# Four images through attention and LSTM before the first gather, and value sums by pairs of heads

## The edit

All four attentions run first, then the LSTM of both pairs, then `prepare`, gathers and transforms; the second pair's LSTM alternates its two chains as the first does. The table of due units has new stages between the chunks of `prepare` 1 to 3. The statistics get a slot per image. Constants that were loaded again after buffers had been shared are loaded once. The value sums, which computed all four heads of a block against 128 output rows, now multiply two heads (18 rows: 8 values and one denominator, twice) with the exponentials of the same two, into four row offsets of 32. One VectorE copy of 384 columns per unit reads them, in place of four small copies per third of a unit on VectorE and ScalarE; the head-row products then pick the right rows. A fourth buffer holds exponentials.

```diff
-JOINT = (False, True)
+JOINT = (False, False)
 ...
-    stages = ((2 * (6 + 3 * NU) + W + PREP_POINTS, 0),
-              (6 + 3 * NU, 47), (PREP_POINTS, 55),
-              (6 + 3 * NU, 101), (W, 130), (PREP_POINTS, 138),
-              (REST[0], 138 + REST[0]), (NT + 1, 153), (NT + 1, 156), (TABLE_POINTS, 160), (2, 162), (REST[1], 162 + REST[1]), (2, 171),
-              (REST[2], 171 + REST[2]), (2, 196), (REST[3], 196 + REST[3]), (NT + 1, 230), (REST[4] - FLUSH, B * UNITS), (FLUSH, B * UNITS))
+    stages = [(B * (6 + 3 * NU) + 2 * W + PREP_POINTS, 0)]
+    for p in range(1, B):
+        stages.append((LEAD[p] + TABLE_POINTS, BEGIN[p]))
+        for m in range(NCH):
+            stages.append((2, CHUNK_AT[p][m]))
+            if m < NCH - 1:
+                stages.append((GAPS[p][m], CHUNK_AT[p][m] + GAPS[p][m]))
+        stages.append((REST[p], CHUNK_AT[p][-1] + REST[p]))
+        if p == 2:
+            stages += [(NT + 1, 153), (NT + 1, 156)]
+        if p == 3:
+            stages += [(NT + 1, 230), (58, B * UNITS), (FLUSH, B * UNITS)]
 ...
-REST = (13, 7, 23, 30, 58 + FLUSH)
-TABLES_BEFORE = (0, 0, 1, 2)
+LEAD = (0, 4, 0, 0)
+BEGIN = (0, 4, 80, 160)
+CHUNK_AT = ((), (6, 28, 52), (82, 100, 124), (162, 171, 196))
+GAPS = ((), (20, 22), (16, 22), (7, 23))
+REST = (0, 24, 26, 30, 58 + FLUSH)
+TABLES_BEFORE = (0, 0, 0, 0)
 ...
-            pt = sb("pt", [HKEYS, SLOTS, 2, 2, 2 * QS], where=a0)
+            pt = sb("pt", [HKEYS, PSLOTS, 2, 2, 2 * QS], where=a0)
 ...
-                def read_high(U, s):
-                    ...
-                    act.activation(sums_to(UU, 2, s), sums_of(2), ACT.Copy)
-                    act.activation(sums_to(UU, 3, s), sums_of(3), ACT.Copy).then_inc(high_read, 1)
 ...
-                def read_low(U, s):
-                    ...
-                    dve.tensor_copy(sums_to(UU, 0, s), sums_of(0))
-                    dve.tensor_copy(sums_to(UU, 1, s), sums_of(1)).then_inc(low_read, 1)
+                def read_sums(U):
+                    UU = NU * p + U
+                    dve.wait_ge(pv_done, NB * (UU + 1))
+                    if U >= J:
+                        dve.wait_ge(misc_done, NM * p + MISC_NUMBER["o", U // J - 1, 1] + 1)
+                    elif p > 0:
+                        dve.wait_ge(misc_done, NM * (p - 1) + MISC_NUMBER["o", NG - 1, 1] + 1)
+                    dve.tensor_copy(osb[:, U % J, :], pv_ps[:, 0:NB * QS]).then_inc(pv_read, 1)
 ...
                         for k in range(2):
-                            for j in range(J):
-                                mm = pe.matmul(misc_ps[C * j:C * (j + 1), N * k:N * (k + 1)], hrows[:, k, :],
-                                               osb[:, (NU * p + J * G + j) % OSLOTS, N * i:N * (i + 1)], start=True, stop=True)
+                            for slot in range(2):
+                                for j in range(J):
+                                    mm = pe.matmul(misc_ps[C * j:C * (j + 1), N * k:N * (k + 1)], hrows[:, i, k, slot, :],
+                                                   osb[:, j, :].rearrange("p (t s q) -> p s t q", s=2, q=QS)[:, slot],
+                                                   start=(slot == 0), stop=(slot == 1))
 ...
                 def sums(U, s):
                     UU = NU * p + U
                     G, j = U // J, U % J
+                    n = NB * UU + 2 * s
                     if s == 0:
                         pe.wait_ge(v_ready, 3 * (NG * p + G) + 3)
-                    wait(pe, low_read, 3 * UU + s)
-                    wait(pe, high_read, 3 * UU + s)
-                    for k in range(2):
-                        n = NB * UU + 2 * s + k
-                        pe.wait_ge(exp_done, n + 1)
-                        for chunk in range(2):
-                            mm = pe.matmul(pv_ps[:, 2 * P * k:2 * P * (k + 1)], values(G % 2, 2 * (2 * s + k) + chunk, j),
-                                           pt[:, n % SLOTS, :, chunk, :], start=(chunk == 0), stop=(chunk == 1))
-                        mm.then_inc(pv_done, 1)
+                        wait(pe, pv_read, UU)
+                    pe.wait_ge(exp_done, n + 2)
+                    for chunk in range(2):
+                        for k in range(2):
+                            for pair in range(2):
+                                at = C * (2 * k + pair)
+                                mm = pe.matmul(pv_ps[at:at + 2 * (D + 1), 2 * QS * s:2 * QS * (s + 1)],
+                                               v[:, G % 2, 2 * (2 * s + k) + chunk, j, 2 * pair:2 * pair + 2, :].rearrange("p h d -> p (h d)"),
+                                               pt[:, (n + k) % PSLOTS, pair, chunk, :], start=(chunk == 0), stop=(chunk == 1))
+                            if chunk == 1:
+                                mm.then_inc(pv_done, 1)
 ...
             attention(0)
             attention(1)
+            attention(2)
+            attention(3)
             lstm(0)
+            lstm(1)
             prepare(0)
-            attention(2)
+            points(LEAD[1])
             prepare(1)
-            attention(3)
-            lstm(1)
+            points(REST[1])
             prepare(2)
-            points(REST[0])
+            points(REST[2])
             transform(0)
             transform(1)
             prepare(3)
```

More of the change, by code:

```diff
@@ L1 @@
+import itertools
 from contextlib import ExitStack
@@ L36 @@
 SLOTS = 3
-OSLOTS = J + 1
-VROW = C * HEADS
-VTILES = NB * 2 * J // 3
+PSLOTS = 4
 K_TERMS = (slice(0, 3), slice(3, 5), slice(5, 6))
@@ L157 @@
 FLUSH = 8
-REST = (13, 7, 23, 30, 58 + FLUSH)
-TABLES_BEFORE = (0, 0, 1, 2)
-CLEARED = (1, 1, 2, 3)
-ATTENDED = (2, 3, 4, 4)
+LEAD = (0, 4, 0, 0)
[4 more added lines that the diff above has]
+TABLES_BEFORE = (0, 0, 0, 0)
+CLEARED = (1, 1, 1, 1)
+ATTENDED = (4, 4, 4, 4)
 DUE = due_units()
@@ L193, in network @@
         hmask = sb("hmask", [P, 2])
-        hrows = sb("hrows", [P, 2, C])
+        hrows = sb("hrows", [P, 2, 2, 2, C])
         wa = sb("wa", [P, 4 * HID], BF16)
@@ L206, in network @@
         std = sb("std", [P, 1])
[L207 to L210, removed]
+        mean = sb("mean", [P, B, 4])
+        rstd = sb("rstd", [P, B, 4])
+        shift = sb("shift", [P, B, 4])
+        stats = sb("stats", [P, B, 4, 6 * NADD])
         index = sb("index", [P, SLOTS2, CH, NTAP], I32)
@@ L302, in network @@
         pool_passed = sem("pool_passed")
+        pv_zero = sem("pv_zero")
         stats_done = sem("stats_done")
@@ L337, in network @@
         pv_done = sem("pv_done")
-        low_read = sem("low_read")
-        high_read = sem("high_read")
+        pv_read = sem("pv_read")
         sums_in_done = sem("sums_in_done")
@@ L496, in sequence_parts @@
             def sequence_parts(pair):
-                sp.wait_ge(x_added, 4 * NG * (pair + 1))
-                for dst, src in ((whh[:, :], w_hh), (wlin[:, :], w_lin)):
-                    sp.dma_start(dst, src).then_inc(steps_in, 16)
+                if pair == 0:
+                    sp.wait_ge(x_added, 2 * NG * B)
+                    for dst, src in ((whh[:, :], w_hh), (wlin[:, :], w_lin)):
+                        sp.dma_start(dst, src).then_inc(steps_in, 16)
                 for k, (first, last) in enumerate(CHUNKS):
@@ L512, in prepare @@
                 for a in range(2):
-                    sp.wait_ge(lin_added[a], W // LIN * (p // 2 + 1))
+                    sp.wait_ge(lin_added[a], 2 * (W // LIN))
                 wait(sp, tab_stored, 16 * len(TSTORES) * p)
                 sp.wait_ge(x_added, 2 * NG * ATTENDED[p])
-                sp.dma_start(base[:, :, :, :].rearrange("p m u n -> p (m u n)"), pix_base).then_inc(base_in, 16)
-                sp.dma_start(cw[:, :, :].rearrange("p t o -> p (t o)"), conv_w).then_inc(taps_in, 16)
+                if p == 0:
+                    sp.dma_start(base[:, :, :, :].rearrange("p m u n -> p (m u n)"), pix_base).then_inc(base_in, 16)
+                    sp.dma_start(cw[:, :, :].rearrange("p t o -> p (t o)"), conv_w).then_inc(taps_in, 16)
                 sp.dma_start(x[C:P, p, HALO - 1, :], x[0:P - C, p, HALO + R - 1, :]).then_inc(halo_in, 16)
@@ L603, in _ @@
                 act.dma_start(dst, src).then_inc(temps_in, 16)
-            for dst, src in ((hrows[:, :, :].rearrange("p k c -> p (k c)"), head_rows),
+            for dst, src in ((hrows[:, :, :, :, :].rearrange("p b k s c -> p (b k s c)"), head_rows),
                              (blin[:, :], b_lin), (wout[:, :, :].rearrange("p t o -> p (t o)"), out_w), (obias[:, :], out_bias)):
@@ L673, in exps @@
                     act.wait_ge(st_done, n + 1)
-                    wait(act, pv_done, n - SLOTS + 1)
-                    act.activation(pt[:, n % SLOTS].rearrange("p a c n -> p (a c n)"), st_ps[n % SLOTS][0:HKEYS, :],
+                    wait(act, pv_done, n - PSLOTS + 1)
+                    act.activation(pt[:, n % PSLOTS].rearrange("p a c n -> p (a c n)"), st_ps[n % SLOTS][0:HKEYS, :],
```

(71 more changed lines are left out.)

61 lines of the change are left out of this document (17 added, 44 removed).

## What the kernel has to compute

```python
x = x + attention(_gn(x))   # 8x8 blocks attend to 14x14 windows: 4 heads of 8 channels, 64 queries, 196 keys
x = x + lstm(_gn(x))        # along the 96 columns of each row, 32 -> hidden 128 -> 32
x = x + deformable(_gn(x))  # 9 taps at learnt offsets, four corners each, then a 3x3 convolution
x = x + transform(_gn(x))   # 8x8 blocks multiplied by a fixed matrix from both sides

# attention                                    # LSTM step
sim = jnp.einsum('bid,bjd->bij', q, k)         # g = xg + h @ W_hh.T ; i, f, gg, o = split(g)
attn = jax.nn.softmax(sim, axis=-1)            # c = sigmoid(f) * c + sigmoid(i) * tanh(gg)
out = jnp.einsum('bij,bjd->bid', attn, v)      # h = sigmoid(o) * tanh(c)

# deformable: x_off = m * sum over corners of g * xp_flat[:, qx * Wp + qy]
```

## Where the time went without the edit

| what | value |
|---|---|
| time, median of 3 runs | 5312.53 us (5302.81 to 5333.8) |
| the profiled execution's own time | 5296.02 us |
| its span in the profile | 5294.2 us |
| TensorE (PE) busy | 2500.4 us, 47% |
| VectorE (DVE) busy | 2204.6 us, 42% |
| ScalarE (ACT) busy | 1142.3 us, 22% |
| GpSimd (POOL) busy | 2582.9 us, 49% |
| gathers (L591), 2592 of them | 2569.5 us, 991 ns each |
| granted TensorE clock, mean | 0.686 |

### Its profile

The page is one execution under the profiler, slowest core; times in us unless marked ns, Lnnn a source line. Parts: engine busy times, 40 slices in busy tenths (PEclk is TensorE's granted clock), DMA queues, the critical chain, the costliest instruction groups (busy, mean ns, idle before and its releaser), DMA issues.

```text
span 5294.2 us, 43783 instructions
## 1 busy us (share of the span) xinstructions
PE 2500.4 (47%) x14728; PEld 2004.4 (38%) x14728; DVE 2204.6 (42%) x4420; ACT 1142.3 (22%) x2646; POOL 2582.9 (49%) x2614
## 2 busy tenths in 40 slices
PE   6979788835556454655546666213112110110112
PEld 4858678634444333544434444112111110110101
DVE  4747655544444354544444445414221322321322
ACT  4647554422222112322222222001000000000000
POOL 1000000056655555555544455666677577577574
PEclk9979999957666666766677788556555555555555
DMA  5424220133232124332122112113111111111111
GB/s 174 143 84 143 71 59 1 57 110 92 87 98 79 48 77 130 99 92 83 56 64 63 32 35 85 43 52 101 41 50 51 36 50 51 44 50 51 37 52 41
DMA packets 192226, 372.67 MB, mean 70 GB/s; under 512 B 59118, under 2 KB 88942, under 8 KB 191998
## 3 DMA queue, kind: packets, MB, share of 16 engines
q1 hardware_dynamic: 106676, 197.94, 12.1%
q0 software_dynamic: 82944, 170.04, 11.4%
q10 hardware_dynamic: 2384, 1.91, 0.1%
HBM read 264.46 MB, written 104.33 MB: 70 GB/s over the span
## 4 chain that ended last, share of the span: by engine, by line
another core or an unknown queue 35%; PE 21%; DVE 15%; issue 11%; POOL 8%; ACT 4%; DMA 0%; DVEq 0%; SPq 0%; ACTq 0%; POOLq 0%
POOL got L591 8%; PE bank L1453 6%; DVE got L904 3%; PE gates L1531 2%; PE gates L1560 2%; DVE mx L985 2%; DVE red L906 1%; PE bank L1642 1%; PE bank L1340 1%; PE gates L1418 1%; DVE samp L909 1%; PE bank L1395 1%; ACT sig L760 1%; PE bank L1381 1%
## 5 line engine op out<-in xcount | busy, mean ns | idle before, releaser
L591 POOL DMA_INDIRECT got<-sample_table,index x2592 | 2569.5, 991 | 2635.8 <-DVE index L1269 1004.4
L1340 PE MATMUL bank<-turned,wout 128*128 128x96 f32 x1728 | 324.6, 364 | 1303.0 <-issue 519.0
L1453 PE MATMUL bank<-pt,v 98*128 98x256 f32 x2304 | 701.4, 454 | 260.1 <-DVE osb L1005 161.3
L1340 PEld LDWEIGHTS bank<-turned,wout 128*128 128x128 f32 x1728 | 313.8, 277 | 1325.3 <-issue 744.4
L1453 PEld LDWEIGHTS bank<-pt,v 98*128 98x128 f32 x2304 | 497.5, 226 | 360.8 <-DVE osb L1005 156.3
L904 DVE TENSOR_TENSOR got<-got,weight 128x1152 f32<-128x1152 f32 x288 | 389.2, 1351 | 562.0 <-DMA got<-sample_table,index 560.9
L985 DVE TENSOR_REDUCE mx<-gates 128x2 f32<-128x392 f32 x576 | 301.0, 560 | 353.0 <-remote 277.4
L675 ACT ACTIVATE pt<-gates 98x512 f32<-98x512 f32 x384 | 226.5, 596 | 642.6 <-remote 319.2
L913 DVE STREAM_TRANSPOSE turned<-samp 128x288 f32<-128x288 f32 x288 | 137.8, 478 | 480.7 <-remote 411.7
L614 ACT ACTIVATE std<-bank,eps 128x1 f32<-128x1 f32 x16 | 4.2, 261 | 1317.7 <-PE bank L1330 791.7
L1004 DVE COPY osb<-bank 32x128 f32<-32x128 f32 x288 | 78.4, 272 | 491.7 <-remote 255.1
(11 more groups left out here) (152 smaller groups left out, 3779.3 us busy)
## 6 DMA issues: line engine op xcount, KB each, us to landing
kst<-k_parts SPq DMA_DIRECT2D x96, 441.0 KB
got<-sample_table,index POOLq DMA_INDIRECT x2592
qst<-q_parts SPq DMA_DIRECT2D x96, 288.0 KB
k_parts<-kp SPq DMA_DIRECT2D x24, 882.0 KB
k_parts<-kp SPq DMA_DIRECT2D x24, 588.0 KB
q_parts<-qp SPq DMA_DIRECT2D x24, 576.0 KB
sample_table<-tab SPq DMA_DIRECT2D x8, 1568.0 KB
q_parts<-qp SPq DMA_DIRECT2D x24, 384.0 KB
```

Of the source, the lines that this page charges most:

```text
L591: pool.indirect_dma_start(out=got[:, uu % RING, n, :], out_offset=None, in_=tables[p], in_offset=bass.IndirectOffsetOnAxis(ap=at, axis=0)) ...
L1340: mm = pe.matmul(out_ps[n % 2][:, at:at + GN], wout[:, tap, :], turned[:, k % 2, tap, :], start=(tap == 0), stop=(tap == NTAP - 1))
L1453: mm = pe.matmul(pv_ps[:, 2 * P * k:2 * P * (k + 1)], values(G % 2, 2 * (2 * s + k) + chunk, j), pt[:, n % SLOTS, :, chunk, :], start=(chu ...
```

## Expected

With overlap lost, the end was front plus gathers: VectorE would bound attention and GpSimd the gathers. 1,795 + 3,725 + 50 = 5,570 us; predicted 5,560 us, range 5,370 to 5,700.

## On the chip

Run time went up by 6.5%.

The changed kernel took 5647.9 us (5633.32 to 5665.11), beside 5304.29 us for the kernel before: a ratio of 1.0648, 95% interval 1.0622 to 1.0673. It is slower, inside the range of 5,370 to 5,700 us and 1.6% above the predicted 5,560 us. The profiled execution took 5642.95 us, its span is 5641.1 us.

A forecast was written before the change was run, and what follows sets the result against it.

The forecast's parts named there:

- the front: Everything before the first gather, four attentions, two LSTMs and the first table in sequence: first gather near 1,795 us, instead of 1,040.
- the gathers: All 2,592 gathers after the front, at 1.437 us each from an old stall and burst: 3,725 us.
- a tail of 50 us: What follows the last gather: some 50 us.
- Four attentions: In front of the gathers: two took 640 us before, four would take about 1,040 us.
- the two LSTMs: After the attentions: an undisturbed LSTM takes 360 us, so two take 715 us.
- the first table: Last part before the first gather: 40 us.
- The value sums overlapped as forecast: TensorE in attention: four new value sums overlap, some 36 ns each, 1,054 instructions in about 38 us.
- 190 us for an image of steady attention: TensorE falls to about 145 us, VectorE becomes the bound, and an image takes 190 us instead of 245.
- The reason given with it: Gather stage: GpSimd sets the 1.437 us per gather, not its neighbours, so taking attention away does not help.
- The strongest way to the other side: Gather stage: 40 us stalls vanish, gathers take 1.303 us each, total about 5,220 us; chance of faster overall 0.13.
- the second LSTM the time of the first one: Second pair's LSTM, now alternating: counted at the undisturbed LSTM's 360 us, two making 715 us.

## Looking back

### Why the prediction was right, and where its sizes were off

The main cause is the lost overlap. Before, a stretch of 2,261 us held 1,246 gathers together with two attentions and a joint LSTM. After, the two attentions take 540 us, the alternating LSTM 360, and 1,246 gathers, at 3,735 / 2,592 = 1.44 us each, 1,795 us: together 2,695, which is 434 us more. The rest of the program gives back 87 us. Two attentions, an LSTM and a table, which led to the first gather in 1,041 us before, take 557 + 365 + 40 = 962 now, and the tail is 7 us shorter. The new order alone, with the old value sums, took 5838.25 us, 526 more than the kernel before; the value sums alone, in the old order, took 5242.34 us, 70 less. So the order is the loss and the value sums are a gain. The gain is larger in the new order, where four attentions run undisturbed: 5838.25 against 5647.9 us, 190 us, of which the attentions make 160 (1,257 us in place of 1,097).

The prediction added up what runs ahead of the first gather (the front), the gathers, and a tail of 50 us. The terms, one by one:

- **The front, predicted at 1,795 us, was 1,862.** This is the term that was mis-sized. Four attentions were put at 1,040 us and took 1,097; the two LSTMs at 715 and took 725; the first table at 40 and took 40. About 20 of the 57 us missing for the attentions are a slip in the sum: 320 us each, as measured before, less the 55 that were to be saved, is 1,060 for four.
- **The value sums overlapped as forecast, if less well.** Their instructions were put at 36 ns by the head-row products of the old trace, which write four groups of 32 rows and overlap. They took 44 ns (44.7 us for 1,024). A product of as many columns that fills the rows, a value projection, took 131 ns before (15.7 us for 120) and 159 in the same stretch after. The Trainium skill's page "TensorEngine Tiling (Array Packing)", section "Theoretical Speedup", puts small matrices of up to 32 at up to four times. The trace agrees: 3.0 times against the product before, 3.6 against the same product beside them.
- **What failed is the step from there to 190 us for an image of steady attention.** TensorE was to fall from some 230 us an image to 145, so that VectorE would become the bound. From 285 to 557 us, a whole image, TensorE was busy 214 us; with the old value sums in the new order it was busy 268 us of 310 for the same image. That is 54 us less in place of 83. TensorE's granted clock was lower as well, 0.77 of full speed over that image for 0.87 with the old value sums, and products that the change did not touch took longer: value projections went from 131 to 159 ns. So an attention got shorter by 36 to 45 us rather than by 55 (330, 310, 310 and 307 us with the old value sums, 285, 272, 269 and 271 with the new). From 360 to 540 us TensorE was busy 157 us and VectorE 130, so TensorE stayed the busier of the two. At that pace, 1,024 of an image's 1,152 value-sum products in 180 us, an image takes some 202 us and not 190.
- **The gathers, predicted at 3,725 us, took 3,735.** The number was right because it was worked out from a stretch of the old trace that had no attention beside it any more. The 1,347 gathers behind the mixed stretch took 1,941 us there, 1.44 us each, as all of them do now. The reason given with it, that the neighbours do not matter and taking attention away does not help the gathers, was wrong. Beside two attentions and an LSTM a gather took 1.81 us, and GpSimd's wait for free slots fell from 852 us to 374. GpSimd does set the stage now: 2,577 us of gathers, 778 of issue between them and 374 of waiting.
- **The strongest way to the other side did not happen.** It was that the stalls of 40 us come from the mixed work and vanish, so that gathers go at the 1.30 us of an undisturbed burst. The stalls come up where VectorE stands before TensorE's output products (first line) or offsets (second line), and those waits were there in the old order too, behind the mixed work, from 3,302 to 5,243 us of the trace before:

```profile
DVE turned L913 <- remote: 375.9, 13, 41.3
...
DVE raw L1254 <- ACT ot L800: 189.5, 3, 81.3
```

  With six of the nine taps of both convolutions left out GpSimd's wait fell from 374 to 130 us, but the time from 5647.9 to 5523.86 us only, as the gathers then took 1.04 us in place of 0.995 on average. 1.40 us per gather is what was reached, never 1.30 over the stage.
- **A part that the prediction passed over:** it gave the second LSTM the time of the first one, which alternates two chains, without a price for the choice. With the joint chain kept for the second pair it took 478 us in place of 360. So the alternation holds the loss down by 115 us.

The total was not luck: the terms add up to 5,570 us, the span was 5,641, and the front alone makes 67 of the 71 us between them.

What stays open is why TensorE's instructions are issued so slowly in parts of the gathers, and what makes a gather longer when the lateness is gone. VectorE's product is not the main reason. With 35 of 36 corners not weighed as well, the gathers took 1.02 us in place of 1.04, and the stage 3,620 us in place of 3,637. Nor does most of the added time sit in gathers that run beside VectorE. Counted one by one in the traces, gathers beside a VectorE instruction took 1.10 us both with all products and with a third of them, while the others went from 0.95 (1,776 gathers) to 1.01 (1,667). The run with a third of the products also computes other offsets and so gathers other rows; whether that is the reason was not tested.

### What to carry to other kernels

Before work is taken out of a stage that one engine's queue bounds, price that queue by itself. A gather took 1.44 us with nothing of attention or LSTM beside it and 1.81 with two attentions and an LSTM, so over 1,246 gathers these neighbours cost some 460 us, where in front they cost their whole 900. A faster part pays where it runs on the path: the same value sums gave 190 us with four attentions in front and 70 with two of them beside the gathers. And if an engine that was full gets less to do, look at its granted clock before the saving is counted: here TensorE got 0.90 in place of 0.99, and part of the saving was lost.

### What the runs showed of the hardware

- **In some stretches TensorE's instructions crawled beside indirect gathers.** Offset products of 0.80 us, at a granted clock of 0.50, the 1.2 GHz level, started 2.8 us apart, one instruction every 1.4 us, with no recorded wait, while gathers went every 1.25 us. At another point of the same trace 36 of them took 11.8 us, also with gathers beside them, so gathers alone do not make the crawl. With six of the nine taps of the convolutions left out the crawl was gone: TensorE's idle time before offset products, with nothing to wait for, fell from 265 us to nothing, and GpSimd's wait by 244 us. Making the offsets ahead, a few products at a time, only moved the wait to the output products (853 to 1,040 us). The Trainium skill's page "Runtime: NRT & Kernel Launch", section "Instruction fetch mechanics", says that an engine's instructions come through a DMA queue of their own, in blocks of 16 KiB, and that this is mostly hidden. The trace has blocks of about that size on one of its two instruction queues (153 packets, 2.51 MB). It has none there from 2,464 to 2,700 us, around a crawl that its timeline shows from 2,479 to 2,575 us, so no such transfer lies in that crawl; its cause stays open.
- **With the faster product its engine got a lower clock.** TensorE at 95% busy in steady attention was granted 0.99 of full speed (80 to 320 us, before); at 87% (157 of 180 us, 360 to 540 us, after) 0.90, between its two levels of 1.2 and 2.4 GHz. Two kernels in the new order that differ in the value sums and their buffers alone were granted 0.87 (old sums) and 0.77 (new ones) over the second image.
- **A gather's length is not fixed.** It took 0.94 us in undisturbed bursts and up to 2.63 us at other times. Of the 247 gathers longer than 1.0 us in the trace after, 206 ran beside a VectorE instruction. The mean rose from 0.995 to 1.04 us in the run with a third of TensorE's convolution products.
